# An attention layer on one core: order of the first query load, places of the last query slices, order of the value products

## The chip, the cores and the metric

The kernel runs on one core of a Trainium2 chip. The metric is the device time of one execution in microseconds (us). The time before is 696.26 us, the median of three runs (695.26, 696.26 and 696.5).

## The reference

A graph attention layer over 2048 nodes with 256 features, 8 heads of 32, all in float32. Biases, scales and the node mask are applied as well; cut to what is computed:

```
h   = relu(layernorm(x));  hs = ln1(h);  ht = ln1(h_target)
q   = (ht @ Wq + bq) / sqrt(32);  k = hs @ Wk + bk;  v = hs @ Wv + bv
p   = softmax(where(adj != 0, q k^T, -1e30))          # 8 heads, 2048 x 2048
ht  = ln2(ht + (p v) @ Wo + bo)
out = x + ht + gelu(ht @ W1) @ W2
```

## The kernel before

**Opening.** Eight steps of 512 rows each (`STEPS`): targets 0, sources 0 to 3, targets 1 to 3. They are numbered k = 0 to 7, so the steps 1 to 4 are sources and 5, 6 and 7 are targets. Each step is normalised by the ScalarE (ACT) and the GpSimd engine (POOL), transposed by the TensorE (PE; `turn`, L1224), shifted by the VectorE (DVE; `shift`, L942) and multiplied with weights (`project`, L1235). A source step also gives values (`project_values`, L1251, two halves). Each projection comes in two slices (c = 0, 1) and is split into two parts, a rounded one that ACT writes (`high`, L751) and the rest that DVE writes (`low`, L956). The split slices go into a ring of four places: `kring`, which lies in the memory of the query tile `qst`, for keys, and `ring_hl`, which lies in the second mask buffer, for queries.

**What SyncE does.** SyncE (SP) issues every DMA, one after the other, on one queue. `stack_keys` (L434) copies a source step's slices into the stacked keys `kst`, 16 DMAs of 128 KB for a step. `store_queries` (L450) writes a target step's two slices to device memory (`parts_scr`, 512 KB each), `store_target` (L461) writes its normalised rows (`ht_scr`, 512 KB), and `load_queries` (L395) reads four DMAs of 256 KB back into one half of `qst`. The order is written out by hand at L464 to L485: queries of step 0, all four key stackings, target 0, a wait for the stackings of the groups 0 and 2 (their ring places share memory with the first half of `qst`), the first query load, then queries and target of the steps 5, 6 and 7, then a wait for all query stores, the second block of the adjacency matrix and the second query load.

**Waits around the ring.** ACT's `high` waits at a ring place until what it held has left it. A key place waits for the stacking, a query place for the store. The two slices of step 7 take the places of the slices of step 5 (L758).

**Main part.** 8 pairs of 256 query rows times 8 heads give 64 units (w). For each unit PE makes four score halves (`scores`, L1304), DVE adds the mask and takes the minimum (`masked_min`, L1036), ACT takes the exponential (`exps`, L790), PE transposes the probabilities in eight pieces through a ring of three accumulators (`turn_probs`, L1315), DVE and ACT copy these out (`copy_full`, L1020 and L800), and PE multiplies with the values (`context`, L1331). Before its first score PE waits for all key stackings (L1398) and for the first query load (L1366). Before their first copy DVE and ACT wait for all four target stores (`s_hts`, L1026 and L806), because the tiles `prob` and `probT` hold the target rows until then; `masked_min` waits for the same at its fifth piece (L1048). The engines go through the order of `step` (L1358, L825, L1072); no loop over units is rolled up on PE.

**PE's order in the opening** is at L1277 to L1301; the lines that matter are

```python
for k in SOURCES[1:]:
    project(k, 0); project(k, 1)
    turn(k + 1)
    project_values(k, 0); project_values(k, 1)
```

Of the kernel before, what the change touches and what calls it, by code (L numbers as in the profile page):

```python
# [8 lines left out]
F32 = mybir.dt.float32  # L9
F32R = mybir.dt.float32r  # L10
# [52 lines left out]
FR = 4  # L63
# [6 lines left out]
def program(nc, x, adj, nodemask, h_target, ln1_scale, ln1_bias, Wq, bq, Wk, bk, Wv, bv, Wo, bo,  # L70
            ln2_scale, ln2_bias, W1, W2, out):
    with ExitStack() as ctx:
        def sb(name, shape, dt=F32):
            return ctx.enter_context(nc.sbuf_tensor(name, shape, dt))

        def sem(name):
            return ctx.enter_context(nc.semaphore(name))
# [17 lines left out]
        cin1 = sb("cin1", [P, DC, GT])  # L95
        cin2 = sb("cin2", [P, DC, GT])
# [41 lines left out]
        ring_hl = mask[:, 1, :, :].rearrange("p a n -> p (a n)").bitcast(F32R).rearrange(  # L138
            "p (r s n) -> p r s n", r=FR, s=2)
        kring = qst[:, :, :, :].rearrange("p b h t -> p (b h t)").rearrange("p (r s n) -> p r s n", r=FR, s=2)  # L140
# [91 lines left out]
        s_hi = sem("high_part")  # L232
        s_lo = sem("low_part")
        s_ve = sem("values_copied")
        s_parts = [sem(f"parts_stored{r}") for r in range(FR)]
        s_kst = [sem(f"keys_stacked{g}") for g in range(NG)]
        s_bo = sem("value_bias_projected")
        s_bo1 = sem("output_bias_added")
# [58 lines left out]
        def rows(a, g):  # L297

            return a.rearrange("(b p) d -> p b d", p=P)[:, g * GB:(g + 1) * GB, :]

        def wait(eng, s, value):

            if isinstance(value, int) and value <= 0:
                return
            eng.wait_ge(s, value)
# [41 lines left out]

        STEPS = [("t", 0)] + [("s", g) for g in range(NG)] + [("t", g) for g in range(1, NG)]
        SOURCES = [k for k, (kind, _) in enumerate(STEPS) if kind == "s"]
        LAST_SOURCE = SOURCES[-1]  # L350

        def is_source(k):
            return STEPS[k][0] == "s"

        def sources_until(k):

            return sum(1 for j in SOURCES if j <= k)

        def targets_until(k):
            return k + 1 - sources_until(k)  # L360

        def tokens(k):
            return xs[k // NG][:, k % NG * GB:(k % NG + 1) * GB, :]

        def turned(k):
            return turned_ring[:, k % 2, :, :]

        def slice_of(k, c):


            return ((sources_until(k) if is_source(k) else targets_until(k)) - 1) * DC + c

        def split_halves(k, c):
            return (kring if is_source(k) else ring_hl)[:, slice_of(k, c) % FR, :, :]

        def stored_until(n):


            return [len([q for q in range(n) if q % FR == r]) for r in range(FR)]

        def projection(k, m):
            return bank[(2, 6)[k % 2] + m]
# [12 lines left out]
        def load_queries(sp, pair, b):  # L395

            for quad in range(4):
                sp.dma_start(
                    qst[HD * quad:HD * (quad + 1), b, :, :].bitcast(F32),
                    parts_scr[QUADRANTS[quad], :, bass.ds(pair * PAIR, PAIR)].rearrange(  # L400
                        "(h d) n -> d h n", d=HD)).then_inc(s_qst[b], 16)

        @block.sync
        def _(sp):
# [29 lines left out]
            def stack_keys(k):  # L434


                g = STEPS[k][1]
                r = slice_of(k, 0) % FR
                sp.wait_ge(s_lo, DC * (k + 1))


                for turn in range(4):
                    for hh in range(HG):
                        quad = (hh + turn) % 4
                        sp.dma_start(
                            kst[HD * quad:HD * (quad + 1), hh:H:HG, g * GT:(g + 1) * GT].bitcast(F32),
                            kring[HD * hh:HD * (hh + 1), r:r + DC, KEY_QUADRANTS[quad], :].bitcast(F32)
                        ).then_inc(s_kst[g], 16)

            def store_queries(k):  # L450

                g = STEPS[k][1]
                for c in range(DC):
                    sp.wait_ge(s_lo, DC * k + c + 1)
                    sp.dma_start(
                        parts_scr[:, c * P:(c + 1) * P, g * GT:(g + 1) * GT].rearrange("s p n -> p s n"),
                        split_halves(k, c).bitcast(F32)).then_inc(s_parts[slice_of(k, c) % FR], 16)

            def store_target(k):

                sp.wait_ge(s_sc, GB * targets_until(k))  # L461
                sp.dma_start(rows(ht_scr, STEPS[k][1]), tokens(k)).then_inc(s_hts, 16)

            store_queries(0)  # L464
            for k in SOURCES:
                stack_keys(k)
            store_target(0)

            for g in range(0, NG, 2):
                sp.wait_ge(s_kst[g], 16 * 4 * HG)  # L470
            for r, n in enumerate(stored_until(DC)):
                wait(sp, s_parts[r], 16 * n)
            load_queries(sp, 0, 0)
            for k in range(LAST_SOURCE + 1, len(STEPS)):
                store_queries(k)
                store_target(k)
            sp.wait_ge(s_bo2, 1)
            sp.dma_start(bias_scr.rearrange("(a d) -> a d", a=1), brow[:, 2, :]).then_inc(s_bst, 16)
            for r, n in enumerate(stored_until(DC * NG)):
                sp.wait_ge(s_parts[r], 16 * n)  # L480
# [249 lines left out]
        def _(act):  # L730
# [20 lines left out]
            def high(k, c):  # L751

                act.wait_ge(s_prj, DC * k + c + 1)
                before = slice_of(k, c) - FR
                if before >= 0 and is_source(k):
                    act.wait_ge(s_kst[before // DC], 16 * 4 * HG)
                elif before >= 0:
                    act.wait_ge(s_parts[before % FR], 16 * (before // FR + 1))  # L758
                act.activation(split_halves(k, c)[:, 0, :], projection(k, c), ACT.Identity,
                               bias=(kbias if is_source(k) else qbias_s)[:, c:c + 1]).then_inc(s_hi, 1)  # L760

# [454 lines left out]
        def _(pe):  # L1216
# [7 lines left out]
            def turn(k):  # L1224

                for c in range(DC):
                    wait(pe, s_tc, DC * (k - 1) + c + 1)
                    for j in range(GB):
                        if c == 0:
                            pe.wait_ge(s_xn, GB * k + j + 1)  # L1230
                        mm = pe.transpose(bank[c][:, j * P:(j + 1) * P], tokens(k)[:, j, c * P:(c + 1) * P],
                                          ident[:])
                    mm.then_inc(s_tp, 1)

            def project(k, m):  # L1235

                w = wqkv[:, 1 if is_source(k) else 0, :, :]
                if k == 0:
                    pe.wait_ge(s_wqs, 1)
                if k == SOURCES[0]:  # L1240
                    pe.wait_ge(s_wk, 16)
                    pe.wait_ge(s_rowsT, 2)
                    pe.wait_ge(s_biases, 3)
                wait(pe, s_lo, DC * (k - 2) + m + 1)
                for c in range(DC):
                    pe.wait_ge(s_tc, DC * k + c + 1)
                    mm = pe.matmul(projection(k, m), w[:, c, m * P:(m + 1) * P], turned(k)[:, c, :],  # L1247
                                   start=(c == 0), stop=(c == DC - 1))
                mm.then_inc(s_prj, 1)

            def project_values(k, half):  # L1251
                n = sources_until(k) - 1
                if n == 0:

                    pe.wait_ge(s_wv, 16)
                wait(pe, s_ve, 2 * (n - 1) + half + 1)
                if k == SOURCES[1] and half == 0:
                    pe.wait_ge(s_bo1, 1)
                for j in (2 * half, 2 * half + 1):
                    for c in range(DC):  # L1260
                        mm = pe.matmul(bank[4 + half][:, j % 2 * D:(j % 2 + 1) * D],  # L1261
                                       turned(k)[:, c, j * P:(j + 1) * P],
                                       wqkv[:, 2, c, :], start=(c == 0), stop=(c == DC - 1))
                mm.then_inc(s_vp, 1)

            def output_bias():

                pe.wait_ge(s_wb, 48)
                pe.wait_ge(s_ve, 1)
                for c in range(DC):  # L1270
                    mm = pe.matmul(bank[4][0:1, 0:D], bias_c[:, DC + c:DC + c + 1], wo_early[:, c, :],
                                   start=(c == 0), stop=(c == DC - 1))
                mm.then_inc(s_bo, 1)
# [12 lines left out]
            for k in SOURCES[1:]:  # L1286
                project(k, 0)
                project(k, 1)
                if k == SOURCES[1]:
                    output_bias()  # L1290
                turn(k + 1)
                project_values(k, 0)
                project_values(k, 1)
            project(5, 0)
            turn(6)
# [263 lines left out]
```

## Time and profile before

| what | value |
|---|---|
| median of three runs | 696.26 us |
| profiled execution, its time | 696.62 us |
| profiled execution, its span | 694.8 us |
| PE busy | 663.1 us, 95% |
| DVE busy | 549.2 us, 79% |
| ACT busy | 527.5 us, 76% |
| mean granted clock of PE | 0.988 |

Times in the trace count from the span's start. What lies around the span is 696.62 - 694.8 = 1.82 us. The granted clock is that of PE, 1.00 being the upper of its two levels (2.4 GHz) and 0.50 the lower (1.2 GHz). A DMA share near 1.00 says that the core's 16 DMA engines were busy all the time.

### The profile page before, as it was taken

Reading aid. Unit: us, or ns where it says so; the run is one execution under the profiler, and the core shown is the slowest. Engines: PE = TensorE matmul, PEld = TensorE weight load, DVE = VectorE, ACT = ScalarE, POOL = GpSimd, SP = SyncE. Lnnn points to the kernel's source line nnn. Section 1 sums busy time; section 2 is a strip of 40 time slices with the busy share of each in tenths; the row PEclk is TensorE's granted clock in tenths of the full one; section 3 lists DMA queues with packets and bytes.
Section 4 is the critical chain, followed back from the end, with each engine's and each line's share of the span. In section 5 each row is a group of like instructions: output and inputs, shape, how many; then the busy total and the mean of one; then the engine's idle time right before and its main releaser. Section 6 shows DMA issues by size and latency. Waiting matters only on the chain.

```text
span 694.8 us, 14882 instructions
## 1 busy us (share of the span) xinstructions
PE 663.1 (95%) x5638; PEld 506.4 (73%) x5638; DVE 549.2 (79%) x1035; ACT 527.5 (76%) x804; POOL 233.5 (34%) x374
## 2 busy tenths in 40 slices
PE   4988499999999999999999999999999998999998
PEld 2555177777777777777777777777777776889887
DVE  6976379889888888988888898888888887746632
ACT  4645179998998999999899999999999973543541
POOL 3445006404611640461164046016304420322231
PEclk9999689999999999999999999999999999999999
DMA  8988960060033006003300600330060012020210
GB/s 298 344 196 200 340 205 1 8 183 10 1 116 83 1 9 183 8 2 126 73 2 8 183 9 1 134 65 1 10 242 10 9 39 88 13 92 1 91 61 31
DMA packets 37808, 60.48 MB, mean 87 GB/s; under 512 B 2765, under 2 KB 28138, under 8 KB 35562
## 3 DMA queue, kind: packets, MB, share of 16 engines
q1 hardware_dynamic: 37738, 59.53, 28.4%
q8 instruction: 45, 0.74, 0.5%
q14 instruction: 25, 0.20, 0.1%
HBM read 40.65 MB, written 10.49 MB: 74 GB/s over the span
## 4 chain that ended last, share of the span: by engine, by line
PE 88%; issue 3%; DVE 3%; ACT 3%; DMA 2%; POOL 1%; SPq 0%; POOLq 0%; DVEq 0%; ACTq 0%
PE score L1310 17%; PE pv L1340 17%; PE trB L1328 12%; PE trC L1328 12%; PE trA L1328 10%; PE score L1247 2%; PE score L1434 2%; DMA parts_scr<-mask 1%; PE trA L1461 1%; PE trB L1261 1%; PE pv L1461 1%; PE trB L1461 1%; PE trA L1463 1%; PE trA L1462 1%; PE trA L1354 1%
## 5 line engine op out<-in xcount | busy, mean ns | idle before, releaser
L1054 DVE CUSTOM_DVE_ANT_0 prob<-score,mask 128x1024 f32<-128x1024 f32 x256 | 302.3, 1218 | 21.4 <-PE score L1310 21.4
L797 ACT ACTIVATE prob<-prob,minrow 128x2048 f32<-128x2048 f32 x128 | 256.1, 2000 | 7.7 <-POOL minrow L674 5.5
L1310 PE MATMUL score<-kst,qst 128*128 128x512 f32 x512 | 184.6, 442 | 8.7 <-DMA qst<-parts_scr 5.8
L674 POOL TENSOR_SCALAR minrow<-minhalf 128x1 f32<-128x1 f32 x128 | 36.9, 288 | 313.0 <-DVE minhalf L1054 271.3
L1340 PE MATMUL pv<-probT,vals 128*32 128x256 f32 x2048 | 123.8, 382 | 0.0
L633 POOL TENSOR_SCALAR mask<-mask 128x256 f32<-128x256 int32 x112 | 120.6, 1077 | 8.9
L1328 PE MATMUL trB<-ident,prob 128*128 128x128 f32 x704 | 108.4, 277 | 0.6 <-ACT prob L797 0.2
L1328 PE MATMUL trC<-ident,prob 128*128 128x128 f32 x704 | 107.4, 275 | 0.4 <-DVE probT L1032 0.2
L1328 PEld LDWEIGHTS trB<-ident,prob 128*128 128x128 f32 x704 | 83.0, 141 | 27.3 <-issue 8.6
L1328 PE MATMUL trA<-ident,prob 128*128 128x128 f32 x640 | 97.9, 276 | 1.6 <-ACT prob L797 1.5
L1328 PEld LDWEIGHTS trC<-ident,prob 128*128 128x128 f32 x704 | 83.4, 141 | 20.2 <-ACT prob L797 6.2
L1328 PEld LDWEIGHTS trA<-ident,prob 128*128 128x128 f32 x640 | 77.3, 141 | 22.3 <-ACT prob L797 6.6
L1340 PEld LDWEIGHTS pv<-probT,vals 128*32 128x32 f32 x2048 | 59.9, 109 | 44.0 <-issue 10.9
L1310 PEld LDWEIGHTS score<-kst,qst 128*128 128x128 f32 x512 | 78.8, 194 | 11.0 <-issue 6.6
L813 ACT ACTIVATE probT<-trA 128x512 f32<-128x512 f32 x112 | 66.5, 593 | 24.2 <-PE trA L1328 24.2
L813 ACT ACTIVATE probT<-trC 128x512 f32<-128x512 f32 x112 | 66.0, 589 | 7.9 <-PE trC L1328 7.8
L813 ACT ACTIVATE probT<-trB 128x512 f32<-128x512 f32 x96 | 56.9, 593 | 12.2 <-PE trB L1328 11.8
L1032 DVE COPY probT<-trB 128x512 f32<-128x512 f32 x80 | 55.0, 687 | 10.3 <-PE trB L1328 8.3
L1032 DVE COPY probT<-trC 128x512 f32<-128x512 f32 x64 | 43.9, 686 | 10.1 <-PE trC L1328 10.1
L1032 DVE COPY probT<-trA 128x512 f32<-128x512 f32 x48 | 33.0, 687 | 9.8 <-PE trA L1328 7.1
L823 ACT ACTIVATE cpart<-pv 128x256 f32<-128x256 f32 x64 | 24.6, 384 | 5.8 <-PE pv L1340 5.8
L1186 DVE TENSOR_TENSOR kst<-prob,kst 128x512 fp32r<-128x512 f32 x24 | 16.1, 682 | 13.8 <-ACT kst L885 13.7
(157 smaller groups left out, 782.1 us busy)
## 6 DMA issues: line engine op xcount, KB each, us to landing
mask<-in_adj SPq DMA_DIRECT2D x8, 2048.0 KB, 9.7
kst<-qst SPq DMA_DIRECT2D x64, 128.0 KB, 2.4
qst<-parts_scr SPq DMA_DIRECT2D x32, 256.0 KB, 10.0
parts_scr<-mask SPq DMA_DIRECT2D x8, 512.0 KB, 7.4
ctx_scr<-csum SPq DMA_DIRECT2D x16, 128.0 KB, 1.9
mask<-in_L_gnn_W SPq DMA_DIRECT2D x2, 1024.0 KB, 6.3
htin<-ht_scr SPq DMA_DIRECT2D x4, 512.0 KB, 5.7
mask<-in_x SPq DMA_DIRECT2D x4, 512.0 KB, 4.0
```

The lines of the kernel that those rows point to most:

```text
L633: pool.tensor_scalar(a, a.bitcast(I32), 0.0, NEG, ALU.is_equal, ALU.mult).then_inc(s_m, 1)
L674: pool.tensor_scalar(minrow[:, t % (MR // 2):t % (MR // 2) + 1], minhalf[:, 2 * t % MR:2 * t % MR + 1], minhalf[:, (2 * t + 1) % MR:(2 * t ...
L797: act.activation(a, a, ACT.Exp, bias=minrow[:, t % (MR // 2):t % (MR // 2) + 1], scale=-1.0, accum_out=denrow[:, p % 2, c, h:h + 1]).then_ ...
L813: act.activation(probT[:, u % 2, b:b + 4, c * P:(c + 1) * P], ring[ring_index(u, j) % RING][:].rearrange("p (s t) -> p s t", t=P), ACT.Cop ...
L823: act.activation(cpart[:, u % CR, :], pv[:, 0:PAIR], ACT.Copy).then_inc(s_ctx, 1)
L1032: dve.tensor_copy(probT[:, u % 2, b:b + 4, c * P:(c + 1) * P], ring[ring_index(u, j) % RING][:].rearrange("p (s t) -> p s t", t=P)).then_i ...
L1054: dve.tensor_tensor_reduce(out=prob[:, (t + PR // 2) % PR, half * CH:(half + 1) * CH], in0=score[n % 2][:], in1=mask[:, p % 2, c, half * C ...
L1186: dve.tensor_tensor(gell[:, f, :], gel[:, f, :], gelh[:, f, :].bitcast(F32), ALU.subtract).then_inc(s_gl, 1)
L1310: mm = pe.matmul(score[n % 2][:, k * GT:(k + 1) * GT], qst[:, p % 2, h, c * P:(c + 1) * P], kst[:, h, at:at + GT], start=True, stop=True)
L1328: mm = pe.transpose(dst[:, b * P:(b + 1) * P], prob[:, (t + PR // 2) % PR, col:col + P], ident[:])
L1340: mm = pe.matmul(pv[HD * j:HD * (j + 1), 0:PAIR], vals[:, sblk, h * HD:(h + 1) * HD], probT[:, u % 2, sblk, :], start=(k == 0), stop=(k == ...
L1461: pe.matmul(dst, wh, ah, start=first, stop=False)
```

## The change

Three edits. The first query load is issued before the stacking of the last source group instead of after all stackings and target 0. The two query slices of step 7 get places of their own in the tiles `cin1` and `cin2` (`QUERY_SLOTS`), with a semaphore each, so `high` no longer waits for the stores of step 5. And in PE's opening the first half of a source step's value products stands ahead of the next step's `turn` instead of behind it.

```diff
-        s_parts = [sem(f"parts_stored{r}") for r in range(FR)]
+        s_parts = [sem(f"parts_stored{r}") for r in range(FR + 2)]
...
+        QUERY_SLOTS = (0, 1, 2, 3, 0, 1, 4, 5)
+
+        def slot_of(k, c):
+            return slice_of(k, c) % FR if is_source(k) else QUERY_SLOTS[slice_of(k, c)]
+
         def split_halves(k, c):
-            return (kring if is_source(k) else ring_hl)[:, slice_of(k, c) % FR, :, :]
+            r = slot_of(k, c)
+            if r < FR:
+                return (kring if is_source(k) else ring_hl)[:, r, :, :]
+            return (cin1, cin2)[r - FR][:, :, :].bitcast(F32R)
...
-            for k in SOURCES:
+            for k in SOURCES[:-1]:
                 stack_keys(k)
-            store_target(0)
 
             for g in range(0, NG, 2):
                 sp.wait_ge(s_kst[g], 16 * 4 * HG)
             for r, n in enumerate(stored_until(DC)):
                 wait(sp, s_parts[r], 16 * n)
             load_queries(sp, 0, 0)
+            stack_keys(LAST_SOURCE)
+            store_target(0)
             for k in range(LAST_SOURCE + 1, len(STEPS)):
...
-                elif before >= 0:
-                    act.wait_ge(s_parts[before % FR], 16 * (before // FR + 1))
+                elif not is_source(k) and stored_until(slice_of(k, c))[slot_of(k, c)]:
+                    act.wait_ge(s_parts[slot_of(k, c)], 16 * stored_until(slice_of(k, c))[slot_of(k, c)])
...
+                project_values(k, 0)
                 turn(k + 1)
-                project_values(k, 0)
                 project_values(k, 1)
```

## Rows read from the trace of the kernel before

**Rows 1.** The page: busy time of PE (share, instructions); the chain by engine.

```profile
PE 663.1 (95%) x5638; PEld 506.4 (73%) x5638; DVE 549.2 (79%) x1035; ACT 527.5 (76%) x804; POOL 233.5 (34%) x374
...
PE 88%; issue 3%; DVE 3%; ACT 3%; DMA 2%; POOL 1%; SPq 0%; POOLq 0%; DVEq 0%; ACTq 0%
```

**Rows 2.** Timeline of PE, ACT, DVE, 77 to 93 us: start, duration, [idle before <-releaser].

```profile
77.43 2.05 PE L1310 MATMUL score<-kst,qst 128*128 128x512 f32 x4 [5.80 <-DMA qst<-parts_scr]
82.34 2.36 PE L1310 MATMUL score<-kst,qst 128*128 128x512 f32 x4 [2.87 <-DVE minhalf L1054]
86.19 1.09 PE L1328 MATMUL trA<-ident,prob 128*128 128x128 f32 x4 [1.48 <-ACT prob L797]
92.73 0.66 PE L1328 MATMUL trC<-ident,prob 128*128 128x128 f32 x4 [0.16 <-DVE probT L1032]
...
78.43 0.69 ACT L759 ACTIVATE mask<-pv,qbias_s 128x512 fp32r<-128x512 f32 x1 [9.51 <-DMA parts_scr<-mask]
83.95 2.00 ACT L797 ACTIVATE prob<-prob,minrow 128x2048 f32<-128x2048 f32 x1 [3.58 <-POOL minrow L674]
89.59 1.99 ACT L797 ACTIVATE prob<-prob,minrow 128x2048 f32<-128x2048 f32 x1
...
81.06 1.21 DVE L1054 CUSTOM_DVE_ANT_0 prob<-score,mask 128x1024 f32<-128x1024 f32 x1
88.75 0.69 DVE L1032 COPY probT<-trA 128x512 f32<-128x512 f32 x1 [2.67 <-DMA ht_scr<-probT]
```

**Rows 3.** Timeline of SP's issues: all stackings, the first 48 of them, then the rest.

```profile
25.41 42.76 SPq L445 DMA_DIRECT2D kst<-qst  x64
...
25.41 32.09 SPq L445 DMA_DIRECT2D kst<-qst  x48
...
68.22 0.59 SPq L462 DMA_DIRECT2D ht_scr<-prob  x1
69.00 2.50 SPq L398 DMA_DIRECT2D qst<-parts_scr  x4
71.55 0.96 SPq L455 DMA_DIRECT2D parts_scr<-mask  x2
73.53 2.76 SPq L455 DMA_DIRECT2D parts_scr<-mask  x2
81.59 1.15 SPq L462 DMA_DIRECT2D ht_scr<-probT  x1
```

**Rows 4.** DMAs, KB each, us to landing; issued at 25.4, 57-58, 68.2, 69.0, 71.1, 81.6.

```profile
kst<-qst SPq DMA_DIRECT2D x1, 128.0 KB, 4.5
...
kst<-qst SPq DMA_DIRECT2D x2, 128.0 KB, 2.4
...
ht_scr<-prob SPq DMA_DIRECT2D x1, 512.0 KB, 3.7
...
qst<-parts_scr SPq DMA_DIRECT2D x1, 256.0 KB, 4.3
...
qst<-parts_scr SPq DMA_DIRECT2D x1, 256.0 KB, 6.2
...
ht_scr<-probT SPq DMA_DIRECT2D x1, 512.0 KB, 7.1
```

**Rows 5.** Busy time by stretch: us, engines, then PE's granted clock, DMA share, GB/s.

```profile
60.00:70.00 10.00, 10.00 (x37) 5.30 (x36) 5.64 (x8) 4.81 (x9) 5.57 (x8) 1.00 0.90 212
...
76.00:78.00 2.00, 0.57 (x2) 0.51 (x3) 0.00 (x0) 0.00 (x0) 0.00 (x0) 0.50 1.04 384
...
84.00:86.00 2.00, 0.71 (x2) 0.00 (x0) 2.00 (x3) 2.00 (x2) 0.00 (x0) 0.50 1.05 406
...
90.00:92.00 2.00, 1.81 (x8) 1.15 (x6) 1.75 (x5) 2.00 (x3) 0.00 (x0) 0.50 0.89 365
92.00:94.00 2.00, 1.84 (x13) 1.48 (x13) 1.30 (x5) 1.63 (x2) 0.28 (x1) 0.96 1.07 446
```

**Rows 6.** Timeline of PE in the opening, the longest gap ahead of a turn.

```profile
53.97 0.73 PE L1231 MATMUL score<-ident,probT 128*128 128x128 f32 x2 [1.36 <-ACT probT L748]
```

More of the change, by code:

```diff
@@ L371, in slice_of @@
             return ((sources_until(k) if is_source(k) else targets_until(k)) - 1) * DC + c
+        QUERY_SLOTS = (0, 1, 2, 3, 0, 1, 4, 5)
+        def slot_of(k, c):
+            return slice_of(k, c) % FR if is_source(k) else QUERY_SLOTS[slice_of(k, c)]
         def split_halves(k, c):
-            return (kring if is_source(k) else ring_hl)[:, slice_of(k, c) % FR, :, :]
+            r = slot_of(k, c)
+            if r < FR:
+                return (kring if is_source(k) else ring_hl)[:, r, :, :]
+            return (cin1, cin2)[r - FR][:, :, :].bitcast(F32R)
         def stored_until(n):
-            return [len([q for q in range(n) if q % FR == r]) for r in range(FR)]
+            return [len([q for q in QUERY_SLOTS[:n] if q == r]) for r in range(FR + 2)]
         def projection(k, m):
@@ L456, in store_queries @@
                         parts_scr[:, c * P:(c + 1) * P, g * GT:(g + 1) * GT].rearrange("s p n -> p s n"),
-                        split_halves(k, c).bitcast(F32)).then_inc(s_parts[slice_of(k, c) % FR], 16)
+                        split_halves(k, c).bitcast(F32)).then_inc(s_parts[slot_of(k, c)], 16)
             def store_target(k):
```

## The prediction

> **What bounds the kernel now.** I read the page first. PE is busy 95% of the span and carries 88% of the chain that ended last [rows 1]. A change that touches only the opening can therefore gain only what lies before PE's unbroken work begins. So the second view was the timeline around the first scores. PE stands idle 5.80 us until the first query load lands, and scores at 77.43. DVE can take the first minimum only at 81.06, because it waits behind the last query slice, which ACT starts at 78.43 after 9.51 us of waiting for a store. The first exponential runs at 83.95, the first transpose at 86.19. Then DVE's first copy, free to start otherwise, stands until 88.75 for the last target store. At 92.73 PE's unbroken work begins [rows 2]. Three doors stand one behind the other: the query load (77.4), the last slice (81.1) and the target stores (88.75). The change opens the first two.
>
> The third view was SP's queue: 64 stackings without a pause, 42.76 us, that is 0.67 us each, then target 0, the loads at 69.00, the stores from 71.55 on, and the last target store at 81.59 [rows 3]. The fourth says when these land (issue plus latency): last load 71.06 + 6.2 = 77.26, last target store 81.59 + 7.1 = 88.69 [rows 4]. The fifth says what limits them: at 76 to 78 and 84 to 86 the DMA share is 1.04 and 1.05 at 384 and 406 GB/s, against 0.90 and 212 during the stackings [rows 5]. From 77.26 to 88.69 nine stores of 512 KB land, 11.43 / 9 = 1.27 us each. The third door is bound by bytes, not by when SP issues.
>
> **Edit 1, the load ahead of the last stacking.** Nothing is added but a wait at a new place. SP ends its 48th stacking issue at 25.41 + 32.09 = 57.50 [rows 3]; this was issued at about 56.9 and lands 2.4 us later, at 59.3 [rows 4]. SP stands until then, with 16 stackings, target 0 and all later stores queued behind it, and the DMA engines run dry. Then the four loads take 2.50 us of issue (to 61.9), the stackings 16 x 0.67 = 10.7 (to 72.6), target 0 0.6, and the stores of the steps 5 to 7 start at 73.2 instead of 71.55.
>
> The landings go by the DMA engines. The four loads took from target 0's landing, 68.22 + 3.7 = 71.92, to 77.26, that is 5.34 us [rows 4]. The first of them is now in transfer from about 61.1 (no more than a stacking's 2.4 us after its issue, less its own 1.3), so they end at 66.4, later than SP can issue the first stackings, which queue up. A queued stacking costs between 0.32 us (128 KB at the 406 GB/s of 84 to 86) and 0.60 (0.90 of the issue's 0.67) [rows 3, 5]; sixteen would end at 71.6 to 76.0, but the last is issued at 72.0 and lands no sooner than 2.4 us later, so the ends are 74.4 and 76.0. I take 75.2, with 0.54 each: the stackings' latency fell from 4.5 to 2.4 us while 16 queued ones went through, (10.7 - 2.1) / 16 [rows 4]. PE's first score waits for the later of loads and stackings: 75.2 instead of 77.43, 2.2 us earlier.
>
> **Edit 2, own places for the last slices.** ACT's 9.51 us go. The slice is then ready when its product is, at about 70 to 73, before the first score, so DVE follows PE: its first minimum comes 1.2 us after the first score begins, at 76.4 instead of 81.06, and the first exponential (2.89 us after that in [rows 2]) at 79.3 instead of 83.95. That is 4.65 us ahead. What is late next: the target stores.
>
> **The third door after the change.** Behind the last stacking now come ten stores of 512 KB, target 0 among them: 75.2 + 10 x 1.27 = 87.9. With the ends above it is 87.1 to 88.7, against 88.69 before. Of 4.65 us only 0.8 is left (0 to 1.6); 1.8 us of dry DMA engines at the new wait stand against the stackings that now run queued. SP is in no part the bound of it: its stores from 73.2 on take no more issue time than before, and its wait for the last slice, which stood between the issues of the second and third step's stores, goes.
>
> **Behind the door.** PE has by then done the first three transposes and six score halves instead of one transpose and about five halves, DVE nothing more (its first copy and fifth minimum both wait for the door), ACT is through its first exponential. DVE now runs copy (0.61 to the next), two minima without the wait for PE between them (1.15 each), so its next copy frees PE's ring at door + 3.6, where before PE went on at 92.73 - 88.75 = 3.98 [rows 2]: 0.35 us gained (0.2 to 0.5; that wait is all that can go).
>
> **The clock.** Before, PE worked from 86.19 without a break, and the granted clock rose at about 92.16 (0.96 of the stretch 92 to 94, so 0.16 us of it at 0.50) [rows 2, 5]; it was full when the unbroken work began. After the change the same first piece (two score pieces near 75 to 80, then transposes and scores from 81.5) ends at about 85.9; PE then has nothing until the first copy ends at 88.5, and one transposition piece until the second exponential ends at door + 2.6 = 90.5. If the clock is still at 1.2 GHz at 91.5, where the unbroken work now begins, PE does half of its work until it rises. From below the price is nothing (the clock rose before the door). From above it rises as long after the last break as in the row: 92.16 - 86.19 = 6.0 us after 90.5, at 96.5, so 5.0 us of half work, 2.5 us lost. Nothing hides it, since PE is the bound from there on. I take 1.0: the score pieces 75 to 80 now lie closer together than the 2.05 and 2.36 us pieces of before (which the 2.87 us gap parted, and the clock stayed at 0.50), so I lean to the lower half.
>
> The Trainium skill, TensorE: Matmul & The Clock Gate, section Part 1: The HAM clock gate, says that the throttled state is the default, that activity releases it, and that the moment of release varies from run to run. This trace is one execution and shows one rise, so it can't bear that out; by that rule the clock's term would be spread between its two ends from execution to execution, and the sum would move by between -1.15 and +1.35 us.
>
> **Edit 3, the turns.** In the opening PE stands 1.36 us ahead of two of the turns [rows 6], and less ahead of a third; half a set of value products now fills that. I cost it at nothing: SP's queue of stackings hides it (SP issues without a pause from 25.41 to 57.5 however early slices come), and what ends the opening is the last stacking, not PE. If that cover were gone it could give back at most those gaps, some 3 us, and it takes nothing, since the halves come in the same number.
>
> **The sum**, against the execution's own time: 696.62 - 0.8 - 0.35 + 1.0 = 696.5. The median of the runs lies 0.36 below this execution, so 696.1 in its terms. What a measurement of this kernel can tell from no change is about 0.2%, 1.4 us.
>
> **Rivals.**
> 1. The gain at the door stays whole because the clock is already full there: 696.26 - 0.8 - 0.35 = 695.1, and 694.2 with the best ends of both (1.6 and 0.5). For it: the closer pieces of PE work. Against it: in the row the clock rose only late in a longer piece. Chance 0.24.
> 2. The stores are not bound by bytes: they move with the first score, or the door isn't last, and 2.2 to 4.65 us come through: 694.1 to 691.6. For it: the last target store is issued some 0.5 us sooner and nothing of SP's waits stands between. Against it: DMA share above 1.0 up to the door. Chance 0.08.
> 3. Slower: PE's work breaks off ahead of the door, the clock comes back 6 us after the last break and the door gains nothing (0.60 us a stacking, a longer dry spell): 696.26 + 2.5 - 0.35 = 698.4; with the door at 87.9 it is 697.6. It decides, with no gain at the door, from 3.5 us of half work on. Chance 0.10. By the same page, section HAM oscillation, a wait for a DMA between bursts of PE work leaves the next burst cold, which is this case.
> 4. The query load doesn't come early, since it only changes places with the stackings: then the last slice's wait goes but the door stays at 88.7, which gives 695.9 to 696.3 (at most the 0.35 behind the door), within the forecast's own range.
>
> Forecast (no measurable change), with case 4: 0.58; its own range is 694.7 to 697.5 (the door's gain from 1.6 to 0, the clock's price from 0.4 to 1.6). Faster by over 0.2% (under 694.9): half of rival 1, all of rival 2 and a little of the forecast's edge, 0.22. Slower (over 697.7): most of rival 3 and an edge, 0.09. The rest, 0.69, is no change. The range reaches from rival 2's slow end to rival 3's middle: 693.9 to 697.6.
>
> **What would show it.** Right: first score near 75, first minimum 1.2 us behind it, first exponential near 79, DVE's first copy still ended by a target store near 88, a gap of PE of about 2.5 us before, a low granted clock behind it. The loads' landing near 66 and the last stacking's near 75 test edit 1; no idle of ACT ahead of step 7's slices tests edit 2; turns without the 1.36 us gap and an opening of PE that ends sooner, with no effect on the first score, test edit 3. Wrong: a first copy well before 87, or PE's unbroken work beginning at full clock before 90.

## The result, and the profile after

The changed kernel takes 697.55 us (median of 14 runs, 696.66 to 698.74) against 696.31 us before (14 runs): a ratio of 1.0019, with a 95% interval of 1.001 to 1.0027. That is slower by about 1.2 us. It lies inside the 0.2% that the prediction called no change and inside its range, but the interval is only 0.17% wide and excludes no change, and the forecast had leant the other way (696.1). The profiled execution after takes 697.2 us, its span 695.4, 0.6 above the span before.

The timeline of SP's issues in the changed kernel (start, duration, as in [rows 3]):

```profile
25.38 31.68 SPq L454 DMA_DIRECT2D kst<-qst  x48
58.90 1.84 SPq L407 DMA_DIRECT2D qst<-parts_scr  x4
60.78 10.23 SPq L454 DMA_DIRECT2D kst<-qst  x16
71.05 0.59 SPq L471 DMA_DIRECT2D ht_scr<-prob  x1
...
81.48 1.29 SPq L471 DMA_DIRECT2D ht_scr<-probT  x1
```

SP stands from 57.06 to 58.90, the new wait. Then come the loads, the last stackings and the ten stores; the last target store is issued at 81.48, 0.1 us sooner than before.

The timeline of PE, ACT and DVE (columns as in [rows 2]):

```profile
51.99 0.52 PE L1241 MATMUL score<-ident,probT 128*128 128x128 f32 x2
...
74.54 2.05 PE L1320 MATMUL score<-kst,qst 128*128 128x512 f32 x4 [6.82 <-DMA kst<-qst]
77.27 2.37 PE L1320 MATMUL score<-kst,qst 128*128 128x512 f32 x4 [0.69 <-DVE minhalf L1064]
81.12 1.08 PE L1338 MATMUL trA<-ident,prob 128*128 128x128 f32 x4 [1.48 <-ACT prob L807]
...
84.41 1.13 PE L1320 MATMUL score<-kst,qst 128*128 128x512 f32 x2
88.71 1.12 PE L1338 MATMUL trA<-ident,prob 128*128 128x128 f32 x4 [3.16 <-DVE probT L1042]
90.59 1.11 PE L1338 MATMUL trB<-ident,prob 128*128 128x128 f32 x4 [0.77 <-ACT prob L807]
91.60 1.12 PE L1338 MATMUL trC<-ident,prob 128*128 128x128 f32 x4
...
98.52 1.93 PE L1350 MATMUL pv<-probT,vals 128*32 128x256 f32 x32
...
66.04 0.69 ACT L769 ACTIVATE cin<-pv,qbias_s 128x512 fp32r<-128x512 f32 x1 [1.03 <-PE pv L1257]
78.88 2.00 ACT L807 ACTIVATE prob<-prob,minrow 128x2048 f32<-128x2048 f32 x1 [10.44 <-POOL minrow L684]
...
75.98 1.23 DVE L1064 CUSTOM_DVE_ANT_0 prob<-score,mask 128x1024 f32<-128x1024 f32 x1 [6.76 <-PE score L1320]
87.96 0.69 DVE L1042 COPY probT<-trA 128x512 f32<-128x512 f32 x1 [6.94 <-DMA ht_scr<-probT]
```

All three edits do what they say: the first score comes 2.9 us sooner than in [rows 2], the last slice (66.04) waits for its product and no longer for a store, the first minimum comes 5.1 us sooner, and the turn at 51.99 has no gap ahead of it where [rows 6] has 1.36 us. Yet DVE's first copy is still released by a target store, at 87.96 against 88.75, after 6.94 us of waiting. PE's unbroken work begins at 91.60, 1.13 us sooner than before, and its first value product comes at 98.52, where before it is

```profile
98.06 1.93 PE L1340 MATMUL pv<-probT,vals 128*32 128x256 f32 x32
```

So the same PE work, from the sixth transposed piece to the first value product, takes 98.06 - 92.73 = 5.33 us before and 98.52 - 91.60 = 6.92 us after: 1.59 us are lost there. From that value product to the end the two profiled executions need the same, 696.62 - 98.06 = 598.56 us before and 697.2 - 98.52 = 598.68 after, so the loss is not further on. The stretches show what differs (columns as in [rows 5]; the granted clock is the first number after POOL's):

```profile
82.00:84.00 2.00, 2.00 (x9) 1.70 (x9) 0.00 (x0) 0.00 (x0) 0.00 (x0) 0.50 1.07 395
84.00:86.00 2.00, 1.55 (x6) 0.89 (x4) 0.00 (x0) 0.00 (x0) 0.00 (x0) 0.67 1.03 374
86.00:88.00 2.00, 0.00 (x0) 0.00 (x0) 0.04 (x1) 0.04 (x1) 0.00 (x0) 1.00 0.92 206
88.00:90.00 2.00, 1.12 (x4) 0.72 (x4) 2.00 (x4) 2.00 (x2) 0.00 (x0) 0.68 0.77 291
90.00:92.00 2.00, 1.41 (x6) 1.12 (x7) 1.79 (x4) 1.61 (x4) 0.28 (x1) 0.50 1.04 442
92.00:94.00 2.00, 2.00 (x10) 1.70 (x8) 0.72 (x2) 2.00 (x3) 0.00 (x0) 0.50 0.95 356
94.00:96.00 2.00, 2.00 (x11) 1.70 (x11) 1.52 (x3) 0.64 (x2) 0.00 (x0) 0.61 1.09 222
```

The clock rose ahead of the door, in the stretch 84 to 86 (0.67: a third of it at 2.4 GHz). PE then had nothing to do, and the clock fell again within 88 to 90, just as the work resumed. It came back only near 95.6 (0.61 in 94 to 96), where before it was full from 92.2 on. The piece of idle time is spent at full clock, the work behind it at half.

### The profile page after: what moved, and what is told of

Same layout as the page of the kernel before. It is cut to its first block, busy times and chain, and to the rows that moved or that the text cites. A ratio compares the mean times of both kernels' runs of the same rounds, so it can differ in the third digit from the quotient of the medians.

```text
span 695.4 us, 14881 instructions
## 1 busy us (share of the span) xinstructions
PE 663.9 (95%) x5638; PEld 507.8 (73%) x5638; DVE 549.3 (79%) x1035; ACT 527.7 (76%) x804; POOL 236.4 (34%) x374
## 4 chain that ended last, share of the span: by engine, by line
PE 82%; SPq 7%; DVE 4%; issue 3%; DMA 2%; ACT 1%; POOL 1%; POOLq 0%; DVEq 0%
PE score L1320 17%; PE pv L1350 17%; PE trB L1338 12%; PE trC L1338 11%; PE trA L1338 10%; SPq L454 6%; PE score L1444 2%; PE trA L1471 1%; SPq L464 1%; PE trA L1364 1%; DMA ht_scr<-probT 1%; PE trA L1473 1%; PE trB L1473 1%; PE trA L1472 1%; PE trB L1472 1%
## 5 line engine op out<-in xcount | busy, mean ns | idle before, releaser
L1320 PEld LDWEIGHTS score<-kst,qst 128*128 128x128 f32 x512 | 79.3, 195 | 9.9 <-issue 7.6
L1042 DVE COPY probT<-trA 128x512 f32<-128x512 f32 x48 | 33.0, 688 | 14.1 <-PE trA L1338 7.0
```

The costliest lines, as they stand in the source:

```text
L1042: dve.tensor_copy(probT[:, u % 2, b:b + 4, c * P:(c + 1) * P], ring[ring_index(u, j) % RING][:].rearrange("p (s t) -> p s t", t=P)).then_i ...
L1320: mm = pe.matmul(score[n % 2][:, k * GT:(k + 1) * GT], qst[:, p % 2, h, c * P:(c + 1) * P], kst[:, h, at:at + GT], start=True, stop=True)
```

## The experiments

Theory A: the door of the target stores moves only 0.8 us, by bytes; the change makes PE run ahead to that door and break off there, so its unbroken work begins at the low clock, and this costs more than the door gives. Rivals: the new wait with its dry DMA engines is what costs (B); the edits do nothing (C); PE's longer idle stretch after the reordered turns costs (D). Every kernel was timed in five rounds beside the kernel before on the same chip. The medians of the kernel before lay between 695.74 and 696.31 us from chip to chip, so kernels are compared by their ratios to it.

### Each edit by itself

**The load alone** (edit 1 of the diff on the kernel before):

```diff
-            for k in SOURCES:
+            for k in SOURCES[:-1]:
                 stack_keys(k)
-            store_target(0)
...
             load_queries(sp, 0, 0)
+            stack_keys(LAST_SOURCE)
+            store_target(0)
```

> Edit 1 alone: the first query load ahead of the last stacking; the last slices keep the places of step 5, the turns their old order. Theory A (the door of the target stores moves 0.8 us by bytes, and the change loses because PE's work breaks off ahead of that door, so that its unbroken work begins at the low clock): here DVE's first minimum still waits for the last slice, near 80, PE works from the first transpose (about 85) into the door without a break of more than about 1 us, the clock rises as before, and the door's gain stays: 695.2 us, 1.1 under before. Rival B (the new wait and the dry DMA engines are what costs): as slow as the whole change, 697.5 us. Rival C (the edits do nothing but noise): 696.3.

Measured 695.15 us, ratio 0.9986 (0.9977 to 0.9995): faster. Timeline of PE and DVE:

```profile
89.13 1.09 PE L1311 MATMUL score<-kst,qst 128*128 128x512 f32 x2
90.06 0.60 PE L1329 MATMUL trA<-ident,prob 128*128 128x128 f32 x4
91.38 0.66 PE L1329 MATMUL trB<-ident,prob 128*128 128x128 f32 x4 [0.72 <-ACT prob L798]
92.26 0.66 PE L1329 MATMUL trC<-ident,prob 128*128 128x128 f32 x4 [0.23 <-DVE probT L1033]
...
97.59 1.93 PE L1341 MATMUL pv<-probT,vals 128*32 128x256 f32 x32
...
80.71 1.21 DVE L1055 CUSTOM_DVE_ANT_0 prob<-score,mask 128x1024 f32<-128x1024 f32 x1
88.61 0.69 DVE L1033 COPY probT<-trA 128x512 f32<-128x512 f32 x1 [2.87 <-DMA ht_scr<-probT]
```

The first minimum is late again (80.71, behind the last slice), PE comes to the door just as it opens and does not stop there (the piece at 90.06 follows without a gap), and from 92.26 to 97.59 it needs 5.33 us, as before. A is borne out, B falls: the new wait is in this kernel too. This profiled execution took 695.83 us, 0.68 more than the median. In it the door came only 0.14 us sooner than in [rows 2] and the unbroken work 0.47 us, so where the rest of the median's gain lies it does not show.

**The places alone** (edit 2; load and turns as before):

> Edit 2 alone: own places for the last two slices; load and turns as before. Theory A: the first score stays at 77.4, the first minimum comes at about 78.7 instead of 81.06, the door stays at 88.7 (nothing of its bytes changes), PE has done its first transposes and scores by 88 and stands until 89.3, so the break is short (about 1 us) and the clock may still be low afterwards: 696.3 to 698, most likely 697. Rival B (edit 1 is what costs): 696.3 or less, since only a wait goes.

Its diff is the hunks on `s_parts`, `QUERY_SLOTS`, `split_halves` and `high`. Measured 696.97 us, ratio 1.0011 (1.0002 to 1.0019): slower by taking away a wait. PE's timeline, and then its stretches, in the profiled execution:

```profile
87.72 1.20 PE L1319 MATMUL score<-kst,qst 128*128 128x512 f32 x2
90.10 0.66 PE L1337 MATMUL trA<-ident,prob 128*128 128x128 f32 x4 [1.18 <-DVE probT L1041]
91.98 0.66 PE L1337 MATMUL trB<-ident,prob 128*128 128x128 f32 x4 [1.23 <-ACT prob L806]
92.98 1.11 PE L1337 MATMUL trC<-ident,prob 128*128 128x128 f32 x4 [0.34 <-DVE probT L1041]
```

```profile
90.00:92.00 2.00, 0.68 (x5) 0.44 (x5) 2.00 (x4) 2.00 (x3) 0.00 (x0) 1.00 1.00 385
92.00:94.00 2.00, 1.66 (x9) 1.42 (x10) 1.52 (x4) 1.61 (x2) 0.28 (x1) 0.72 1.00 426
94.00:96.00 2.00, 2.00 (x8) 1.63 (x8) 0.90 (x1) 1.55 (x4) 0.00 (x0) 0.50 1.02 322
```

Here the clock was full behind the door, but after the thin work there (0.68 us busy of 2) it fell within 92 to 94, when the unbroken work began. This execution is the slowest of the eleven, 697.92 us at a mean granted clock of 0.985. Nine of the other ten, from 696.73 to 697.28 us, have 0.988, as most executions of the kernel before have. So the profile shows what can happen, but whether the clock is also what makes the median slower stays open for this edit alone.

**The turns alone** (edit 3), and **load and turns** (edits 1 and 3):

```diff
+                project_values(k, 0)
                 turn(k + 1)
-                project_values(k, 0)
```

> Edit 3 alone: the value products' first half ahead of the next turn. All theories: PE's opening ends 3 to 4 us sooner, the first score and the door stay where SP's queue and the stores' bytes put them, so 696.1 us, no change. If the turns cost something by themselves (a longer idle stretch of PE ahead of the first score), 697 or more.

Measured 696.08 us, ratio 1.0004 (0.9995 to 1.0013): no change. PE ends its opening at 68 and then waits 9.35 us for the load instead of 5.80:

```profile
77.40 2.05 PE L1310 MATMUL score<-kst,qst 128*128 128x512 f32 x4 [9.35 <-DMA qst<-parts_scr]
```

> Edits 1 and 3, without the own places of the last slices. Theory A (it is edit 2, which lets PE run ahead to the door and break off there, that turns the gain into a loss): as edit 1 alone, 695.2 us, 2.3 under the whole change. Rival D (the turns are what spoils edit 1, by PE's longer idle stretch): 696.5 to 697.5.

Measured 695.48 us, ratio 0.999 (0.9981 to 0.9999). D falls. Edit 1 gives 0.14%, edit 2 takes 0.11%, edit 3 nothing, each to within 0.09%. Together they would about cancel, and the change is slower by 0.19%; added to edits 1 and 3, edit 2 costs 0.29%. With the load early as well, PE runs ahead further and its break at the door is 3.16 us instead of 1.18.

### The clock by itself

**Idle work up to the door.** PE transposes the identity into an accumulator that nobody reads, wherever it would stand.

```diff
                     scores(i, UCH * w + 1)
+                if isinstance(i, int) and i == 0 and w == 0:
+                    idle_work(trA, 8)
+                if isinstance(i, int) and i == 0 and w == 1:
+                    idle_work(pv, 44)
...
+            pe.wait_ge(s_ve, 2 * NG)
+            idle_work(trA, 60)
```

The 60 stand after the opening's last product, behind a wait for the copied values; the 8 are in the first unit, with 20 more behind its last score (not shown), and the 44 in the second unit, ahead of the door.

> The whole change, plus idle transposes of the identity on PE (60 after the opening's last product, 8, 20 and 44 between the first score and transpose pieces) that fill PE's gaps up to the door; no result is changed. Theory A: the granted clock is 1.00 from the opening through the door; the door stays near 88.0, PE's unbroken work begins near 91.3 at full clock: 695.2 us, that is 2.3 under the change and 1.1 under before. Rival B (the loss is not the clock): 697.5 us or more, since the idle work can only delay.

Measured 698.68 us, ratio 1.0029 (1.0015 to 1.0044): the median missed. The twelve executions fall into groups by their mean granted clock:

```
clock 1.000           695.70  695.88  696.01
clock 0.998           697.75  698.54  698.81  698.95
clock 0.994 to 0.995  698.42  699.66  700.08  700.13  700.34
```

The instructions are the same in all twelve. Where the clock never fell, the time is 695.9; the profiled one (698.81) shows it falling behind the door, where PE had 0.55 and 0.77 us of work in 2 us each:

```profile
90.00:92.00 2.00, 0.55 (x4) 0.42 (x4) 1.30 (x2) 1.30 (x2) 0.00 (x0) 1.00 0.78 277
92.00:94.00 2.00, 0.77 (x4) 0.67 (x4) 2.00 (x5) 1.76 (x3) 0.16 (x1) 0.84 1.02 430
94.00:96.00 2.00, 2.00 (x9) 1.52 (x8) 0.97 (x2) 1.85 (x1) 0.12 (x1) 0.50 0.93 382
```

In that execution the door also came later, at 90.70:

```profile
90.70 0.69 DVE L1042 COPY probT<-trA 128x512 f32<-128x512 f32 x1 [9.10 <-DMA ht_scr<-probT]
```

So this run points to the clock without pricing it.

**Less idle work**, from the first score on: 3 behind the second score piece, 6 behind the fourth, 12 behind the sixth, 5 behind the first piece after the door.

> The whole change, with little idle work, only from the first score on: 3 idle transposes behind the second score piece, 6 behind the fourth, 12 behind the sixth (ahead of the door) and 5 behind the first piece after it; no result is changed. The order of the stores and the door stay. Theory A (the loss is the half clock of PE's unbroken work behind the door): PE works from about 74.5 to the door with short breaks only, the clock rises before 88 and stays, the door comes at 88 (up to 0.5 later, as idle work slowed the stores once), and the time is 695.5 us, 2 under the change. If the clock does not matter, or falls again behind the door: 697.5 or more.

Measured 697.02 us, ratio 1.0017 (1.0008 to 1.0026): missed. The clock had risen by 78, so the 12 took 1.47 us, too short to reach the door, and PE stood for 4.48 us up to the door; the clock was low again behind it:

```profile
86.00:88.00 2.00, 0.00 (x0) 0.00 (x0) 0.00 (x0) 0.00 (x0) 0.00 (x0) 1.00 0.45 154
88.00:90.00 2.00, 0.87 (x4) 0.87 (x5) 1.62 (x2) 1.62 (x2) 0.00 (x0) 0.56 0.73 201
90.00:92.00 2.00, 2.00 (x11) 1.66 (x9) 1.96 (x5) 1.60 (x4) 0.28 (x1) 0.50 1.03 434
```

**Idle work through the door**: the same with 46 instead of 12, and 10 instead of 5.

> The whole change with 3 and 6 idle transposes behind the second and the fourth score piece as before, but 46 behind the sixth (5 us at full clock, up to the door) and 10 behind the first piece after the door (up to the second exponential); no result is changed. In the run with 12 and 5 the clock had risen by 78, the idle work ended at 84.6 and the clock was low again at 89. Theory A: here the clock stays full through the door, PE's unbroken work begins at full clock, and the same work from the sixth transposed piece to the first value product takes 5.3 us as in the kernel before, not 6.9: 695.5 us, or 696 if idle work slows the stores by half a microsecond. Where an execution's clock has not risen by 81, the idle work itself runs at half clock and delays the door's work: 699 and more. If the clock is not the cause: 697.5 with the clock full.

Measured 695.49 us, ratio 0.9995 (0.9986 to 1.0004), eleven executions from 695.03 to 697.19. PE's timeline and its stretches:

```profile
84.16 5.18 PE L1414 MATMUL pv<-ident 128*128 128x128 f32 x46
89.73 0.65 PE L1338 MATMUL trA<-ident,prob 128*128 128x128 f32 x4 [0.39 <-DVE probT L1042]
...
92.62 0.66 PE L1338 MATMUL trC<-ident,prob 128*128 128x128 f32 x4 [0.35 <-DVE probT L1042]
...
97.95 1.93 PE L1350 MATMUL pv<-probT,vals 128*32 128x256 f32 x32
```

```profile
88.00:90.00 2.00, 1.61 (x15) 1.38 (x14) 1.02 (x2) 1.02 (x2) 0.00 (x0) 1.00 0.49 110
92.00:94.00 2.00, 1.65 (x14) 1.28 (x12) 1.27 (x3) 1.62 (x2) 0.28 (x1) 1.00 1.00 426
```

DVE's first copy, which is the door, in the same execution:

```profile
88.98 0.69 DVE L1042 COPY probT<-trA 128x512 f32<-128x512 f32 x1 [7.19 <-DMA ht_scr<-probT]
```

With 65 transposes more than the changed kernel it is 2.1 us faster by the medians, 0.24% by the ratios (1.0019 to 0.9995), and the piece from 92.62 to 97.95 takes 5.33 us again. In this execution (696.37 us) the door came 1.02 us later than in the change's, and PE went on 3.64 us behind it in both; what makes it the shorter of the two is the 1.59 us of this piece. So the clock is the cause of the loss, on the kernel's own order of stores.

### The door by itself

**Targets first**: the three later target stores ahead of the query stores, on the whole change. The bytes are the same.

```diff
             for k in range(LAST_SOURCE + 1, len(STEPS)):
+                store_target(k)
+            for k in range(LAST_SOURCE + 1, len(STEPS)):
                 store_queries(k)
-                store_target(k)
```

> The whole change, with the three later target stores issued ahead of the three steps' query stores (the bytes are the same, only their order differs). Theory A, its part on the door: the last target store then lands after 4 instead of 10 stores of 512 KB, at 74.5 + 4 x 1.27 = 79.6, before the first transpose, so DVE's first copy comes near 81.7 and PE's unbroken work begins near 81; the clock is low for its first 4 to 6 us: 691 to 692 us. Rival B (something else than the target stores holds the first copy, or all bytes of the opening do): 697 us, no gain.

Measured 691.31 us, ratio 0.9924 (0.9911 to 0.9937). DVE's first copy is released by PE's transpose, no longer by a store:

```profile
82.68 0.69 DVE L1043 COPY probT<-trA 128x512 f32<-128x512 f32 x1 [1.32 <-PE trA L1339]
```

The door was the order of the stores. With it gone the changed kernel is 0.76% under the kernel before. How much of that the new order would give on the kernel before, without the three edits, was not run.

**Three versions on top of it.** Idle work of 60, 8 and 20 up to the first transpose:

> The whole change with the target stores first, plus idle transposes of the identity on PE (60 after the opening's last product, 8 and 20 between the first score pieces), which fill PE's gaps up to the first transpose; no result is changed. With the door gone the first transposes and scores run at full clock, if nothing behind them breaks PE's work again: the second exponential starts near 83.2 instead of 84.7 and 689.8 us follows. Against it: idle work slowed the stores in the run before (the last target store landed at 90.7 instead of 88.0), and 1 us of that would bring 691.

Measured 690.69 us (689.51 to 692.0), ratio 0.9928 (0.9916 to 0.994), with the clock at 1.0 in all six executions: no better than without, by the intervals. The stackings beside the 60 transposes took longer (last section); that this cost what the clock gave is argued, not shown.

Four of the last 16 stackings ahead of the wait and the load, so that SP does not stand:

```diff
+            stack_keys(LAST_SOURCE, slice(0, 4))
             for g in range(0, NG, 2):
                 sp.wait_ge(s_kst[g], 16 * 4 * HG)
```

> The whole change with the target stores first, and four of the last group's sixteen stackings issued ahead of the wait and the query load, so that SP and the DMA engines have work while the 48th stacking lands. If the dry DMA engines at the new wait cost what the prediction says (1.8 us, of which the queued stackings give some back), the first score comes at 73.3 instead of 74.9 and the time is 690.0 us. If the first score goes by SP's issues alone or by the bytes, 691.3.

Measured 690.6 us (690.48 to 692.0), ratio 0.9932 (0.9918 to 0.9945). The first score came at 73.87 instead of 74.88, but the intervals don't part the times.

Both, with only 3 and 6 idle transposes behind the second and the fourth score piece:

> Target stores first, four stackings ahead of the wait, and 3 and 6 idle transposes of the identity behind the second and the fourth score piece, so that PE's work from the first score to the first transposes has no long break; no result is changed. The first score near 73.9 as without the idle work; if the clock then rises by 81 instead of near 85, the first transposes and the second exponential come 1 us sooner: 689.6 us. If it rises no sooner, 690.6 as before.

Measured 688.83 us (four runs, 688.35 to 689.47), ratio 0.99 (0.9885 to 0.9916): 1% under the kernel before, and the lowest median here, though its interval still touches that of targets first alone (from 0.9911). Its granted clock is 0.94 in 78 to 80 and 1.00 from 80 on.

## Why the prediction was right or wrong

- **Edit 1, the load.** Right: last load near 66 (its door is not the later one), first score 74.5 for 75.2. SP stood for 1.84 us for the 1.8 forecast.
- **Edit 2, the places.** Right in time: first minimum 76.0 for 76.4, first exponential 78.9 for 79.3. Nothing of it came through at the door, as forecast.
- **The third door.** Right: 87.96 for 87.9, to the tenth by luck, since two errors cancel: the first score, released by the last stacking, came 0.66 us sooner than forecast, and the ten stores took 87.96 - 74.54 = 13.42 us instead of 12.7. That it is a matter of what stands ahead of the last target store is shown by targets first, which moved nothing but the order; that bytes are what counts rests on the DMA share, 1.07 and 1.03 in 82 to 86.
- **Behind the door.** Right: PE went on at door + 3.64 (forecast 3.6), so 0.34 us gained (0.35).
- **Edit 3, the turns.** Right: nothing, 696.08 by itself.
- **The clock.** This is the step that failed: "I take 1.0", in the lower half between 0 and 2.5. In the profile the low clock took 1.59 us. The medians leave 2.4 (+1.24 measured, plus the 0.8 and 0.35 that the door gave) if all the rest is put down to the clock; the two profiled executions lie 0.31 us above and 0.35 below their medians, so part of the difference may be that spread. Idle work through the door gave back 2.1. The error was in the lower end, "From below the price is nothing (the clock rose before the door)". It did rise before the door, near 85.3, which the closer score pieces had made me lean on, and that was worth nothing: through 3.16 us without work it fell again, and the thin work behind the door (0.77 us of gap around one piece) left it low. A full clock at the door had to survive into the unbroken work (from 91.6 on in the change), and in none of the profiles of the change, of edit 2 alone or of the idle work that ended short did it. The upper end (a rise at 96.5) was the nearer one: 95.6. Two figures beside this step were off as well: with 1.0 taken between 0 and 2.5 the sum moves by -1.0 to +1.5 us, not by -1.15 to +1.35, and the measurement told 0.19% from no change, finer than the 0.2% allowed for.
- **The rivals.** Rival 3, slower because the clock comes back late, is what happened in mechanism, with the door's gain in place; I gave it 0.10 and priced it, at this door, at 697.6, which is the measured time, in part by luck: its loss was 2.5 us where the profile shows 1.59. By the rule of the Trainium skill that stood with it (TensorE: Matmul & The Clock Gate, section HAM oscillation) a wait for a DMA between bursts of PE work leaves the next burst cold. The trace agrees (0.50 in 90 to 94, after 3.16 us without work), though PE waited here for DVE's copy, which waited for a store. The same page of the Trainium skill remarks, in Part 1: The HAM clock gate, that the moment of release varies from run to run. The twelve executions of one kernel at three levels of mean clock (1.000, 0.998, 0.994 to 0.995) are in line with that, though a mean shows how long the clock was low and not when it rose. Rival 1 (the door's gain whole) is what the load alone comes to by its median, 695.15 for 695.1, but its profile shows 0.47 us of that gain, so the agreement to the tenth proves little. Rival 2 needed another order of stores.

What stays open: the medians give a price of 2.4 and the idle work gives back 2.1 (1.7 by the ratios); whether the rest is the idle work's own cost was not tried.

## What to carry to other kernels

Where several waits stand one behind the other, find the last one and what sets it before removing the first ones; here two lines that reorder stores took 0.95% off the changed kernel (ratio 1.0019 to 0.9924), where the change's best edit takes 0.14%. An engine that is let run ahead to a wait it cannot pass may be worse off than one that arrives late, if its clock depends on being busy: price the break, and the thin work behind it, not only the wait. When a clock's price has two ends, ask of the cheap end whether the state it needs lasts until the work that profits.

## What the runs showed of the hardware

- The last 16 stackings went slower beside idle work on PE. SP issued them in 10.23 us with targets first, and in 11.05 us with targets first and the 60 idle transposes beside them:

```profile
61.28 10.23 SPq L454 DMA_DIRECT2D kst<-qst  x16
...
60.60 11.05 SPq L454 DMA_DIRECT2D kst<-qst  x16
```

The first idle-work run, with the same 60, has 10.98 us, and the five other profiles that issue them in one go without the 60 have 10.20 to 10.24. The cause was not tried. The ten stores behind them give no such clear picture: from the first score to the door they took 14.7 us in the first idle-work run, 14.1 and 13.7 in the two with less idle work, 13.4 in the change, and 13.0 and 12.7 in the load alone and in load and turns, which have no idle work either; one profile each.

- The granted clock can rise and fall within 4 us: in the changed kernel from about 85.3 to 88.7 (0.67, 1.00 and 0.68 in the three stretches from 84 to 90). Executions of one kernel, with the same instructions, took from 695.7 to 700.3 us in the first idle-work run, the slower ones at a lower mean clock (1.000 down to 0.994).
